# Graph network kernel: gathered codes, joined one-hot tiles, a rotating order of PSUM banks, idle matmuls, and an earlier diagonal

### What is the reference?

```python
# first layer
h = feat @ W.T
s = jax.ops.segment_sum(h[src], dst, num_segments=N)
cnt = jax.ops.segment_sum(jnp.ones(...), dst, num_segments=N)
x = _layernorm(x + jnp.where(cnt > 0, s / jnp.maximum(cnt, 1.0), 0.0))
# second layer, R = 2
h = x
for t in range(2):
    msg_in = jnp.concatenate([h[dst], h[src], e], axis=1)
    a = msg_in @ W_msg[t] + b_msg[t]
    act = jnp.where(has_msg, segment_sum(a, dst) / safe_deg, act)
    h = _gru_cell(act, h, W_ih[t], W_hh[t], b_ih[t], b_hh[t])
x = _layernorm(x + h)
```

### What was edited?

- The codes of all 625 groups are gathered from `src` and `dst` by pointers; the key array, its store to DRAM and its gather are gone.
- The low and high one-hot tiles of a batch become one tile, written by one VectorE instruction.
- The PSUM bank of a unit is chosen by `(it * SU + u) % 5`, so the rotation continues across steps.
- `x` is loaded in two halves after the first gather, transposed two blocks at a time, and multiplied with a block-diagonal weight, two blocks at a time.
- 22 matmuls on a tile of ones, whose results are not used, run before and after the first search matmul.
- The order within a build step changes: GCN blocks, edge windows, the normalizing activations and the take-up of GCN sums move; the step after the first has an order of its own.
- One `bn_stats` over two interleaved blocks replaces two `bn_stats` and two `bn_aggr`.
- In the first round VectorE writes the diagonal for `spread(t + 2)` before the gates of tile t, and ScalarE's copy of `spread(0)` comes at t = 6 instead of t = 4.

```diff
+WARM = 500
...
-            sp.wait_ge(key_ready, 1)
-            sp.dma_start(key_dram.rearrange("(p c) -> p c", c=EC), key[0:P, :]).then_inc(key_out, 16)
...
+            def gather(into, whole, j, landed):
+                pool.indirect_dma_start(out=into, out_offset=None, in_=whole.rearrange("(n o) -> n o", o=1),
+                                        in_offset=bass.IndirectOffsetOnAxis(ap=ptr_i[0:P, j:j + 1], axis=0)
+                                        ).then_inc(landed, 16)
+            gather(sw_i[0:P, 0, :], src, 0, kwin0_in)
+            gather(dw_i[0:P, 0, :], dst, 0, kwin0_in)
             pool.wait_ge(ptrs_ready, 2)
-            pool.indirect_dma_start(out=ewin_i[0:P, :], out_offset=None, in_=dst.rearrange("(n o) -> n o", o=1),
-                                    in_offset=bass.IndirectOffsetOnAxis(ap=ptr_i[0:P, 5:6], axis=0)
-                                    ).then_inc(ewin_in, 16)
+            gather(ewin_i[0:P, :], dst, 5, ewin_in)
+            for j in range(1, 5):
+                pool.wait_ge(ptrs_ready, 3 if j < 3 else 4)
+                gather(sw_i[0:P, j, :], src, j, kwin_in)
+                gather(dw_i[0:P, j, :], dst, j, kwin_in)
...
-            pool.wait_ge(key_out, 16)
-            key_rows = key_dram.rearrange("(n o) -> n o", o=1)
-            for j in range(1, 5):
-                pool.wait_ge(ptrs_ready, 3)
-                pool.indirect_dma_start(out=kwin[0:P, j, :], out_offset=None, in_=key_rows,
-                                        in_offset=bass.IndirectOffsetOnAxis(ap=ptr_i[0:P, j:j + 1], axis=0)
-                                        ).then_inc(kwin_in, 16)
...
+            v.memset(yparts_flat, 1.0).then_inc(yone_ready, 1)
...
+            passed(slice(0, P))
+            picks(slice(0, P))
+            passed(slice(P, 6 * P))
...
             dve.wait_ge(consts, 9)
             count(0)
             pointers(0, 1)
+            picks(slice(P, 6 * P))
             count(1)
             pointers(5, 6)
-            for n in range(2, 6):
-                count(n)
-            pointers(1, 5)
+            count(2)
+            count(3)
+            pointers(1, 3)
...
+            low_codes(slice(0, 1))
+            fifths(slice(0, 1))
+            high_codes(slice(0, 1), 1)
+            count(4)
+            count(5)
+            pointers(3, 5)
...
+            def pair_stats(y, b):
+                if b + 1 < NB:
+                    two = y[0:P, b:b + 2, :].rearrange("p b f -> p f b")
+                else:
+                    two = y[0:P, b, :].unsqueeze(2).to_broadcast([P, H, 2])
+                return v.bn_stats(mv[0:P, b:b + 2, :].rearrange("p b s -> p (b s)"), two)
...
                 ch.add(v.tensor_scalar(rnode[0:P, sl], S[:, :, 2 * H], 1.0, None, ALU.max))
-                ch.done(v.tensor_scalar(gsum[0:P, 0:n, :], S[:, :, H:2 * H], 1.0 / LO, None, ALU.mult))
-                ch.add(v.reciprocal(rnode[0:P, sl], rnode[0:P, sl]))
-                v.tensor_tensor(gsum[0:P, 0:n, :], gsum[0:P, 0:n, :], S[:, :, 0:H], ALU.add).then_inc(gcn_done, 1)
+                ch.wait()
+                ch.done(v.reciprocal(rnode[0:P, sl], rnode[0:P, sl]))
+                v.tensor_tensor(gsum[0:P, 0:n, :], S[:, :, 0:2 * H], rnode[0:P, sl].unsqueeze(2).to_broadcast([P, n, 2 * H]),
+                                ALU.mult).then_inc(gcn_done, 1)
                 dve.wait_ge(gcn_done, i + 1)
-                ch.wait()
-                for k in range(n):
-                    b = 2 * i + k
-                    ch.add(v.scalar_tensor_tensor(X0[0:P, b, :], gsum[0:P, k, :], rnode[0:P, b:b + 1], X0[0:P, b, :],
-                                                  ALU.mult, ALU.add))
-                ch.wait()
-                for k in range(n):
-                    ch.add(v.bn_stats(gst[0:P, k, :], X0[0:P, 2 * i + k, :]))
-                ch.wait()
-                for k in range(n):
-                    ch.add(v.bn_aggr(mv[0:P, 2 * i + k, :], gst[0:P, k, :]))
-                ch.wait()
+                ch.done(v.tensor_tensor(X0[0:P, sl, :], X0[0:P, sl, :], gsum[0:P, 0:n, 0:H], ALU.add))
+                ch.done(v.scalar_tensor_tensor(X0[0:P, sl, :], gsum[0:P, 0:n, H:2 * H], 1.0 / LO, X0[0:P, sl, :],
+                                               ALU.mult, ALU.add))
+                ch.done(pair_stats(X0, 2 * i))
...
-                if at == (0, 3):
-                    y_rest(0)
-                if at == (0, 4):
-                    y_rest(1)
+                if (0, 3) <= at <= (1, 3):
+                    y_rest(6 * it + i - 3)
                 if at == (0, 5):
-                    y_rest(2)
-                    y_rest(3)
+                    dve.wait_ge(kwin_in, 8 * 16)
+                    low_codes(slice(1, 5))
                 if at == (1, 0):
-                    y_rest(4)
+                    fifths(slice(1, 5))
                 if at == (1, 1):
-                    y_rest(5)
-                    y_rest(6)
-                if at == (1, 5):
-                    dve.wait_ge(win_t, 3)
-                    low_codes(slice(P, NG), bank(4, 4 * P))
-                if at == (2, 0):
-                    high_codes(slice(P, NG))
+                    high_codes(slice(1, 5), 4)
                 if at == (2, 3):
                     dve.wait_ge(codes_twice, 4)
-                if it >= 2 and i == 1:
+                if it >= 2 and i == 0:
                     gcn_take(it - 2)
-                if it >= 2 and i == 5:
+                if it >= 2 and i == 4:
                     gcn_scale(it - 2)
...
                 dve.wait_ge(unit_ready, it * SU + (UCREDIT + (2 * (i - 2) if i > 2 else (-5, -3, 0)[i])))
-                for two, codes in ((one_lo[i % 3], lo2), (one_hi[i % 3], hi2)):
-                    v.tensor_tensor(
-                        two[:, 0:m, 0:KW].rearrange("p g (k t) -> p g k t", t=2),
-                        codes[:, bass.ds(it * SG + first, m), :].unsqueeze(2).to_broadcast([128, m, KW // 2, 2]),
-                        iota_k[:, 0:KW].rearrange("p (k t) -> p k t", t=2).unsqueeze(1).to_broadcast([128, m, KW // 2, 2]),
-                        ALU.is_equal).then_inc(one_ready, 1)
-            def one_es(it, ns):
+                v.tensor_tensor(
+                    one[i % 3][:, 0:2 * m, 0:KW].rearrange("p g (k t) -> p g k t", t=2),
+                    codes[:, it * SG + first:it * SG + first + m, :, :].rearrange("p g c t -> p (g c) t").unsqueeze(2
+                        ).to_broadcast([128, 2 * m, KW // 2, 2]),
+                    iota_k[:, 0:KW].rearrange("p (k t) -> p k t", t=2).unsqueeze(1).to_broadcast([128, 2 * m, KW // 2, 2]),
+                    ALU.is_equal).then_inc(one_ready, 1)
...
+            def one_es(it, k):
                 if it:
-                    dve.wait_ge(e_used, it * SS)
...
             def build_step(it, ng, ns):
                 for i in range(6):
                     checks(it, i)
                     one_hots(it, i, ng)
-                    if i == 2:
-                        one_es(it, ns)
+                    if i == 1:
+                        one_es(it, 0)
+                    if i == 3 and ns > 5:
+                        one_es(it, 5)
...
-                for i, b in enumerate(blocks_of(t)):
-                    ch.add(v.bn_stats(bst[0:P, i, :], y[0:P, b, :]))
-                ch.wait()
-                for i, b in enumerate(blocks_of(t)):
-                    ch.add(v.bn_aggr(mv[0:P, b, :], bst[0:P, i, :]))
+                for b in blocks_of(t)[::2]:
+                    ch.add(pair_stats(y, b))
...
                     for t in range(NT):
-                        gru(r, t, gen)
                         if r == 0 and t + 2 < NT and not gen:
                             spread(t + 2)
+                        gru(r, t, gen)
...
+            for lo, at in ((0, 0), (H, 2 * H)):
+                act.activation(w0bd[lo:lo + H, at:at + H], bank(6)[lo:lo + H, 0:H], ACT.Copy)
+                ins = act.activation(w0bd[lo:lo + H, at + H:at + 2 * H], bank(6)[lo:lo + H, 0:H], ACT.Copy, scale=LO)
...
+                for k, at in enumerate(((1, 9), (2, 0))):
                     if (it, u) == at:
-                        act.wait_ge(codes_ready, 1 + k)
-                        act.activation(dst2[:, lo:hi, :], codes[:, lo:hi].unsqueeze(2).to_broadcast([128, hi - lo, 2]),
+                        act.wait_ge(win_t, 3 + k)
...
-                if it >= 2 and u == 4:
+                if it >= 2 and u == 0:
                     gcn_std(it - 2)
-                if it >= 2 and u == (11 if it < ITS else 6):
+                if it >= 2 and u == (9 if it < ITS else 6):
                     gcn_norm(it - 2)
...
                 act.activation(
                     a3_unit(it, u, n),
-                    bank(UBANK[u % 5], n * P).rearrange("p (g s d) -> p s g d", g=n, d=GD), ACT.Copy
+                    bank(UBANK[(it * SU + u) % 5], n * P).rearrange("p (g s d) -> p s g d", g=n, d=GD), ACT.Copy
                 ).then_inc(unit_free, 1)
...
```

(165 more changed lines are left out.)

173 lines of the change are left out of this document (81 added, 92 removed).

### Where does the old version spend its time?

How to read it: one execution, slowest core, us unless ns; L and a number is a source line. 1 busy time by engine, 2 the same in 40 slices (tenths; PEclk the granted TensorE clock), 3 DMA queues, 4 the chain that set the end, 5 groups by cost and what they waited for, 6 DMA issues and landing times.

```text
span 374.2 us, 8301 instructions
## 1 busy us (share of the span) xinstructions
PE 319.7 (85%) x3034; PEld 255.9 (68%) x3034; DVE 228.6 (61%) x616; ACT 149.7 (40%) x327; POOL 36.7 (10%) x85
## 2 busy tenths in 40 slices
PE   0968998889889889888988986896999999999950
PEld 0537887879889889888988985454555656666640
DVE  2639230699879888999888643323444442455583
ACT  1124333356655753665466465531222221111411
POOL 6400401010110110011001000111110100000001
PEclk9999999999889889999988988998999999999985
DMA  5450112041242251344224200000000000000012
GB/s 106 112 153 25 42 59 70 2 142 56 87 142 58 86 140 60 100 130 136 64 86 142 73 2 0 0 2 0 2 0 1 2 1 2 0 0 2 0 42 50
DMA packets 24563, 20.35 MB, mean 54 GB/s; under 512 B 9488, under 2 KB 23601, under 8 KB 24524
## 3 DMA queue, kind: packets, MB, share of 16 engines
q1 hardware_dynamic: 18674, 14.99, 14.1%
q0 software_dynamic: 1856, 3.80, 3.6%
q10 hardware_dynamic: 3994, 1.03, 1.3%
HBM read 18.78 MB, written 1.01 MB: 53 GB/s over the span
## 4 chain that ended last, share of the span: by engine, by line
PE 68%; DVE 15%; ACT 9%; issue 3%; DMA 3%; POOL 0%; DVEq 0%; SPq 0%; ACTq 0%; PEldq 0%
PE PS L1252 16%; PE PS L1261 12%; PE PS L1222 11%; PE PS L1336 9%; PE PS L1377 5%; PE PS L1381 4%; ACT big L1042 3%; PE PS L1242 3%; ACT X L1021 2%; PE PS L1392 2%; DVE rdeg L716 2%; DMA big<-in_dst,big 2%; DVE work L782 1%; PE PS L1366 1%; PE PS L1233 1%
## 5 line engine op out<-in xcount | busy, mean ns | idle before, releaser
L1042 ACT ACTIVATE big<-PS 128x500 f16<-128x500 f32 (+2 forms) x163 | 83.6, 571 | 67.5 <-PE PS L1222 67.0
L716 DVE TENSOR_TENSOR rdeg<-work,rdeg 128x1008 bf16<-128x1008 bf16 (+1 forms) x127 | 81.9, 684 | 20.8 <-PE PS L1222 11.8
L1336 PE MATMUL PS<-big,work 125*128 125x500 f16 (+1 forms) x350 | 69.2, 350 | 0.0
L1252 PE MATMUL PS<-work 128*64 128x25 f32 x1000 | 66.7, 223 | 0.0
L1252 PEld LDWEIGHTS PS<-work 128*64 128x64 f32 x1000 | 64.1, 145 | 3.2 <-issue 0.9
L1336 PEld LDWEIGHTS PS<-big,work 125*128 125x128 f16 x350 | 31.9, 96 | 32.0 <-issue 0.3
L1222 PE MATMUL PS<-rdeg 128*128 128x125 bf16 x401 | 38.8, 250 | 15.3 <-ACT big L1042 10.8
L1261 PE MATMUL PS<-work,big 125*125 125x129 f16 x625 | 51.1, 251 | 0.0
L1261 PEld LDWEIGHTS PS<-work,big 125*125 125x125 f16 x625 | 49.6, 168 | 0.0
L1222 PEld LDWEIGHTS PS<-rdeg 128*128 128x128 bf16 x401 | 29.5, 113 | 21.2 <-ACT big L1042 8.4
L835 DVE TENSOR_TENSOR work<-work,PS 125x256 f32<-125x256 f32 (+1 forms) x14 | 5.5, 392 | 52.2 <-ACT work L1126 52.1
(11 more groups left out here) (204 smaller groups left out, 310.3 us busy)
## 6 DMA issues: line engine op xcount, KB each, us to landing
work<-in_edge_attr SPq DMA_DIRECT2D x101, 128.0 KB, 2.3
work<-in_edge_attr POOLq DMA_DIRECT2D x24, 128.0 KB, 2.9
X<-in_x ACTq DMA_DIRECT2D x1, 781.2 KB
out<-work SPq DMA_DIRECT2D x1, 500.0 KB
out<-work SPq DMA_DIRECT2D x1, 250.0 KB
big<-in_dst SPq DMA_DIRECT2D x1, 207.5 KB
big<-in_src SPq DMA_DIRECT2D x1, 207.5 KB
key_scratch<-big SPq DMA_DIRECT2D x1, 207.5 KB
```

Of the source, the lines that this page charges most:

```text
L716: v.tensor_tensor(two[:, 0:m, 0:KW].rearrange("p g (k t) -> p g k t", t=2), codes[:, bass.ds(it * SG + first, m), :].unsqueeze(2).to_broad ...
L1042: act.activation(a3_unit(it, u, n), bank(UBANK[u % 5], n * P).rearrange("p (g s d) -> p s g d", g=n, d=GD), ACT.Copy).then_inc(unit_free, 1)
L1252: ins = mm(PS[H:128, 5, s * SD:(s + 1) * SD], ering[:, s, c, :], one_e[:, s, c, :], start=(c == 0), stop=(c == SC - 1))
L1336: ins = mm(bank(S % 2, w), parts[S // NT][0:P, s, :], a3_tile(t, s)[0:P], start=(s == 0), stop=(s == NB - 1))
```

### How fast was the old version?

| | |
|---|---|
| measured time, median of 3 | 375.33 us |
| profiled execution: its time / its span | 375.83 us / 374.2 us |
| mean granted TensorE clock | 0.939 |
| TensorE matmul busy | 319.7 us (85%), 3034 instructions |
| VectorE busy | 228.6 us (61%), 616 instructions |
| ScalarE busy | 149.7 us (40%) |
| GpSimd busy | 36.7 us (10%) |

### What did the forecast say?

TensorE was taken to bound the kernel almost throughout, with waits for ScalarE at the end of build steps. 375.3 - 19 - 7 - 5 - 3 - 1 - 6 = 334.3 us; predicted 334 us, range 317 to 350.

### What happened to the run time?

Change in run time: -9.4%.

The changed kernel takes 339.81 us against 375.37 us, a ratio of 0.906 (95% interval 0.901 to 0.911): 35.6 us less. The profiled execution took 340.62 us, with a span of 338.9 us.

The account below looks back on a forecast made before the run.

Parts of the forecast that it names:

- the stall: End of each build step: TensorE waits for ScalarE, 1.73 us on the chain; forecast to shrink to about 0.4 us.
- rotating banks and moved activations end the stall: Build steps: continuing the bank order and moving the normalizing activations should cut TensorE's wait to about 0.4 us.
- the lower clock in GCN blocks follows the stall: Build steps: some of the 13.3 us is GCN blocks at a lower granted clock, which seems to follow TensorE's wait.
- VectorE's relief takes it out of the way: Build steps: joined one-hot tiles and shorter statistics free VectorE, close behind TensorE; no separate size given.
- the idle matmuls: First step: if they make it run at the later rate, 12 us go; chance one in four, counted as 3 us.
- The first steps and the start: Before the nine steps: no key-code wait about 7 us, paired blocks 5 us in seven tiles, the start 1 us.
- The nine steps: Build, 94.51 to 214.24 us: steps fall from 13.3 to 11.2 us each, 9 x 2.1 = 19 us.
- The first round: After the build: next diagonal written before the gates saves 4.5 us; with later ScalarE copy and fewer statistics 6 us.
- A lower clock throughout the denser build: Whole build: TensorE work stretches by a fifth, some 27 us, unit copies still bind, about 376 us; chance of slower 0.03.

### Why was the prediction right, and which term was wrong?

The forecast was 334 us, in a range of 317 to 350 us; the kernel took 339.8 us against 375.4 us.

- **Main cause: TensorE no longer waits for ScalarE at the end of each build step.** Before, a step ended with two unit copies (0.59 and 0.49 us) and two normalizing activations (0.65 us) on the chain. TensorE lost two gaps there, 0.43 and 0.65 us, and in most steps it then ran for a while at its lower clock; steps took 13.3 us on average. After, an undisturbed step takes 11.22 us, all of it TensorE's work; 11.2 us was forecast. Ten steps became 18.7 us shorter. Putting back the old bank order, the late activations and the old places of GCN blocks and edge windows together, with all else of the change kept, brought the stall back and cost 20.3 us (360.12 us).
- **How the 18.7 us divide**, an estimate from the periods: a step with the stall and without the low clock took 12.41 us before, so the stall itself was worth 1.2 us in each of ten steps, 11.9 us. A step with both took 13.74 us, so the low clock was worth another 1.3 us in each of seven, 9.3 us. The kernel after gives back 2.8 us (114.99 instead of 112.2 us), most of it in three steps with VectorE on the chain and one slow block (35.95 instead of 33.66 us). That leaves 18.4 us.
- **That rotating banks and moved activations end the stall**: right in effect, incomplete as a reason. In the old kernel the rotation alone gave 10.6 us (362.84 against 373.47 us), and in the new one taking it away cost nothing (339.09 us). Activations put late again cost 0.37 us a step. Edge windows of 1.04 us now stand behind the last units, and ScalarE copies meanwhile; the reorderings cover for each other. The new places alone were not tried.
- **That the lower clock in GCN blocks follows the stall**: borne out for this stall, though not as a rule. The blocks behind it took 2.27 to 2.41 us instead of 1.47 us in seven of the ten steps 3 to 12 before. With the three reorderings put back, the low rate (2.3 to 2.6 us) came back with the stall in nine steps, and the step of 12.38 us became one of 13.67 us. But with the rotating banks alone in the old kernel TensorE waited 1.0 to 1.4 us for VectorE four times, longer than either gap of the stall, and the block behind each was at the higher rate. In three of the ten steps the same stall was without effect too, and in the new kernel a single gap of 0.63 us stood before the one slow block. What decides is open. The Trainium skill ("TensorE: Matmul & The Clock Gate", section "Loop structure matters more than you think") says that a long DMA wait between matmuls lets TensorE go cold, while a copy out of PSUM beside them does not. The traces agree on the second half: in the new kernel ScalarE was busy 7.8 us of a step, mostly with copies, while the blocks took 1.47 us. No DMA wait was tried here.
- **VectorE's relief takes it out of the way**: a condition, tested in part. With the rotation alone in the old kernel VectorE set steps of 12.2 us, so something had to give there. With the joined one-hots split again the kernel took 340.82 us, within the noise; splitting costs VectorE only 0.07 us a pair (1.19 instead of 1.12 us from start to start), 0.4 us a step. The shorter statistics and the new take-up of GCN sums, from which the rest would have to come, were not undone. VectorE is still close: it was on the chain from 105 to 119 us.
- **The step that failed is the idle matmuls, put at a gain of 3 us.** They cost time: without them the kernel took 335.12 us, 4.7 us less (2.9 us less by the ratios to the kernel before, whose time differed between the two measurements). They raise the clock at about 10 us (the search matmuls of 426 columns then take 0.22 us each instead of 0.41 us), but it is down again by some 17 us, before the first step begins. It comes up once more by 38 us, as it does without them, but falls at about 40 us and stays down to about 50 us, while without them it stays up until then. With -4.7 in place of +3 the sum reads 342 us. What makes it fall is open: TensorE also stood 1.66 us before the transposes at 38.82 us there and 1.01 us without the idle matmuls, and no run separates the two.
- **The first steps and the start, put at 13 us without the idle matmuls** (7 for the key codes in the two steps before the nine, 5 for paired blocks, 1 for the start): more came. Without idle matmuls the kernel had gained 17.6 us up to the first GCN block of step 3 (97.73 to 80.12 us), where the nine steps of the forecast begin. Paired blocks take 1.8 us a y tile at the low rate instead of 2.0 us and half the transposes, and the wait for the key array is gone. In its place VectorE computes the codes of four windows in steps 0 and 1. Of what the transposes behind the 1.66 us wait for, only the second half of `x` had not long been there, but an earlier load was not tried.
- **The nine steps, put at 19 us** (2.1 us each): 16.0 us in the traces (119.73 to 103.76 us), as not every step was undisturbed. This shortfall and the surplus at the start partly cancel, so that the sum comes as near as it does is in part luck.
- **The first round, put at 6 us** (4.5 of them for the next diagonal written before the gates, 0.92 us five times): 5.1 us in the traces, from the last matmul of the build to the end (150.01 to 144.95 us). The 0.92 us before each mean was not worth its whole length: the tiles' period fell from 9.94 to 9.59 us, as TensorE's own sweep (5.28 us), dense matmuls and spreads fill 9.59 us. The larger part came at the first two tiles: 21.8 us before, 18.6 us after. TensorE waits 2.23 instead of 3.34 us before the first mean there, and the two bias matmuls behind it take 0.59 instead of 1.06 us: the granted clock is 1.00 there (220 to 230 us) instead of 0.83 (250 to 260 us).
- **A lower clock throughout the denser build**, named as the strongest way to no gain, did not come: the granted clock read 1.00 from 70 to 110 us and from 130 to 190 us, with blocks of 1.47 us.

### What carries over to other kernels?

A wait that repeats in a loop can be worth more than its length, if the clock falls behind it: here gaps of 1.08 us a step were worth about 2 us a step. Whether it falls has to be looked up in the durations behind the wait, as longer waits left it up. Read the length of a wait from the waiting engine's own rows, too: the chain showed 1.73 us of the other engine's work. Before crediting one of several reorderings, undo them one at a time and all together: here the bank order alone cost nothing and the late activations some 1.4 us, within the noise, while these two and the old places together cost 20.3 us. Idle matmuls at the start can cost more than they bring when other, sparser work stands between them and the first dense work; try the kernel without them.

### What did the runs show of the hardware that was not expected?

- The granted clock of the profile can read 1.00 where TensorE runs at the lower of its levels (1.2 GHz). In the kernel before it read 1.00 from 0 to 80 us, while 40 edge matmul records took 4.39 us against 2.44 us later. In the kernel after it reads 0.50 from 20 to 35 us, with weight matmuls of the same length in both (0.72 and 0.75 us), after the clock had once been up. The durations decide, and the mean granted clocks of the two kernels (0.939 and 0.917) do not say which ran at the lower level for longer. The Trainium skill ("TensorE: Matmul & The Clock Gate", section "Seeing it yourself") warns that the clock events of a trace can be unreliable; this case agrees (1.00 where the durations are those of the lower level).
- 22 idle matmuls at the start made the following f32 work slower, not faster: the stretch from the second adjacency batch (31 us) to the GCN block of step 2 was 4.4 us longer with them, though they ended at 12 us.
- Two gaps of TensorE of 0.43 and 0.65 us, four matmuls apart, were followed by the lower level in seven of ten steps of the kernel before; single gaps of 1.0 to 1.4 us in the same kernel with rotating banks were not, in any of four. In the changed kernel one gap of 0.63 us was. The length of the last wait alone does not tell.
- A VectorE comparison of 2016 bf16 elements is recorded with 1205 ns and one of 1008 with 679 ns, which looks like 150 ns an instruction beside its elements. But successive records overlap: from start to start one of 2016 took 1.12 us and two of 1008 took 1.19 us, so one instruction less saved 0.07 us.
